# Gated cross-attention with a routed feed-forward layer: four experts parked instead of seven, three split in place, and a new order behind the attention

### What does this kernel compute?

```python
x = x + tanh(g_xattn) * attention(layernorm(x), ctx, ctx)      # projections, softmax, Wo
z = layernorm(x)
shared = swiglu(z @ sw1 + sb1) @ sw2 + sb2
probs  = softmax(z @ gate_w + gate_b)                          # 8 experts, the best 2 kept
routed = sum over the 2 of probs[e] * (swiglu(z @ rw1[e] + rb1[e]) @ rw2[e] + rb2[e])
x = x + tanh(g_ffn) * (shared + routed)
```

### Which lines change?

- Four experts (3 to 6) are parked, in units 3, 5, 7 and 9; the raw load of the next one is issued in the unit behind, after that unit's maxima. The second raw buffer goes away.
- Three experts (0 to 2) are loaded raw to their final places as the last batch's units leave them, and GpSimd splits them there.
- The blank rows are written in unit 11 instead of behind the second scatter. The blanking of the bias rows goes from GpSimd to ScalarE.
- The loads of experts 5 and 6 are issued behind the first four and the first eight tiles' loads; TensorE waits for each expert's weights by a count from the table, not for all of them ahead of the first tile.
- `r_attn(3)`, which turns the last batch's attention output, goes ahead of several routing steps on TensorE and ScalarE; ranking 1 leaves the attention and, on VectorE, it and ranking 2 stand ahead of `r_sum(3)` there. The order of the shared expert's steps changes with it.

GpSimd, before and after (diff cut):

```diff
-                elif n == 2 + LATE:
+                elif n == 10:
                     scale_bias()
+                elif n == 11:
+                    blank_rows()
...
-                elif n < 2 + LATE:
-                    stage(n - 2)
+                elif n in (3, 5, 7, 9):
+                    stage((n - 3) // 2)
+                elif n in (4, 6, 8):
+                    raw_in((n - 2) // 2)
+                elif n >= UNITS - 3:
+                    split_placed(n - UNITS + 3)
             bias_x(NB - 1)
+            split_placed(PLACED - 1)
```

```diff
+            def split_placed(e):
+                hi, lo = w_half(e, 0), w_half(e, 1)
+                raw, row = placed_raw[:, e, WCOLS:2 * WCOLS], placed_raw[:, e, 0:2 * FF]
+                pool.wait_ge(pl_ld[e], 80)
+                nc.gpsimd.tensor_tensor(raw[:, 0:2 * FF], raw[:, 0:2 * FF], row, ALU.subtract).then_inc(pl_c, 1)
+                nc.gpsimd.tensor_tensor(raw[0:P - 1, 2 * FF:4 * FF], raw[0:P - 1, 2 * FF:4 * FF], row[0:P - 1], ALU.subtract).then_inc(pl_c, 1)
+                pool.wait_ge(pl_c, 3 * e + 2)
+                nc.gpsimd.tensor_copy(hi, raw).then_inc(pl_c, 1)
+                pool.wait_ge(pl_c, 3 * e + 3)
+                nc.gpsimd.tensor_tensor(lo, raw, hi.bitcast(F32), ALU.subtract).then_inc(wl_pos, 1)
```

SyncE in the last batch and behind it:

```diff
-            sp.wait_ge(wp_st, 32 * LATE)
             for u in range(NG):
-                if u == 2:
-                    load_output(1)
                 unit_dmas(NB - 1, u, True)
                 if u:
                     sp.wait_ge(s_full, HG * KT * (UNITS - NG + u))
-                    late_weights(LATE - NG + u - 1, u - 1)
+                    place(u - 1)
                 if u == 2:
+                    load_output(1)
                     load_output(2)
             sp.wait_ge(s_full, HG * KT * UNITS)
-            late_weights(LATE - 1, NG - 1)
+            sp.wait_ge(wp_st, 32 * PARKED)
+            late_weights(PLACED)
...
             for i in range(4):
                 load_tile(i)
+            sp.wait_ge(o_taken, UNITS + 1)
+            sp.wait_ge(at_full, NB)
+            late_weights(PLACED + 2)
             store_base(2)
             store_base(3)
-            for i in range(4, TILES_R):
+            for i in range(4, 8):
+                load_tile(i)
+            late_weights(PLACED + 3)
+            for i in range(8, ZG):
+                load_tile(i)
```

TensorE and VectorE behind the attention:

```diff
-            pe.wait_ge(w_ok, EARLY)
+            r_logits(2)
             r_attn(3)
-            first(0, 0)
-            r_prefix(2)
+            r_lturn(2)
+            pe.wait_ge(w_ok, EARLY)
+            first(0, 0, (0,))
+            r_prefix(1)
+            first(0, 0, (1,))
             r_wo(3)
+            r_prefix(2)
             first(0, 1)
             first(1, 0)
             r_turn(3)
...
+            r_choose(1)
+            r_shift(2)
+            r_slots(1)
             r_choose(2)
-            r_slots(2)
-            gate(0, 0)
-            gated_low(0, 0)
             r_sum(3)
+            gate(0, 0)
+            r_slots(2)
             r_scale(3)
+            gated_low(0, 0)
             gate(0, 1)
+            r_low(3)
             gate(1, 0)
-            r_low(3)
```

More of the change, by code:

```diff
@@ L54 @@
 LATE = NE - EARLY
+PLACED = 3
+PARKED = LATE - PLACED
 UNIT = 128
@@ L79, in build @@
     acc = dram("acc", [NB * NQ + (1 + SPARES) * P, D], F32)
-    w_parts = dram("w_parts", [LATE, P, 2 * WCOLS], F32)
+    w_parts = dram("w_parts", [PARKED, P, 2 * WCOLS], F32)
     b1_rows = dram("b1_rows", [NE, 2 * FF], F32)
@@ L144, in build @@
         sb("shift", [P, QT * D + 2 * 2 * DT * BLK + DT * D + DT * BLK - YB * D + 4], F32, sZ)
-        brow2 = sb("brow2", [P, NE, D], BF16, sZ)
+        brow2 = sb("brow2", [P, NE + 1, D], BF16, sZ)
         sZ.close()
[L147 to L150, removed]
         a_in, zT0, wo_s, aT, zT1, zT2, zx012, pt, small, cmp, rank, chosen, before, held, uone, slf, slot_f, slot_u, nt2, tok, spare = (
@@ L201, in build @@
         kq = nc.alloc_sbuf_tensor_at("kq", [MROWS, NG, HG * (NK + NQ)], BF16, offset=kq_at)
+        placed_raw = nc.alloc_sbuf_tensor_at("placed_raw", [P, PLACED, 2 * WCOLS], F32, offset=kq_at)
         kst = kq[:, :, 0:HG * NK].rearrange("r u (h t) -> r u h t", h=HG)
@@ L263, in build @@
         y_taken = sem("y_taken"); base_st = sem("base_stored")
-        wp_hi = sem("staged_hi"); wp_ok = sem("staged_lo"); wp_st = sem("staged_stored"); wl_ld = sem("late_weights_in")
+        wp_hi = sem("staged_hi"); wp_ok = sem("staged_lo"); wp_st = sem("staged_stored"); wl_ld = sem("late_weights_in"); pl_ld = [sem(f"placed_in{s}") for s in range(PLACED)]; pl_c = sem("placed_chain"); wl_pos = sem("late_weights_ready")
         zg_ld = [sem(f"tile_in{s}") for s in range(ZG)]
@@ L271, in w_at @@
         def w_at(e):
-            return LU + WU * e if e < LATE else WU * (e - LATE)
+            return LU + WU * ((e + LATE - NG) % LATE) if e < LATE else WU * (e - LATE)
         def raw_of(e):
@@ L281, in w2, with w_half @@
             return wall[:, w_at(e) + 12 * part + 8:w_at(e) + 12 * part + 12]
+        def w_half(e, part):
+            return wall[:, w_at(e) + 12 * part:w_at(e) + 12 * (part + 1)].rearrange("p u c -> p (u c)")
         def g_parts(b):
@@ L305, in add_waits, with placed @@
                 tab[0:1, at:at + n], engines=(engine,), min_val=16, max_val=16 * TAB)[1]
+        def placed(engine, at, n):
+            return nc.values_load_multi_w_load_instructions(
+                tab[0:1, at:at + n], engines=(engine,), min_val=1, max_val=NE)[1]
         T_W, T_E, T_ROW, T_WAIT = NR, NR + TAB, NR + 2 * TAB, NR + 3 * TAB
@@ L448, in _, with late_weights, place @@
                 sp.wait_ge(v_st[s], 16 + 16 * NB)
-            def late_weights(e, nth):
-                if nth:
-                    sp.wait_ge(wl_ld, 16 * nth)
-                sp.dma_start(wall[:, w_at(e):w_at(e) + WU].rearrange("p u c -> p (u c)").bitcast(F32),
-                             w_parts[e]).then_inc(wl_ld, 16)
+            def late_weights(e):
+                n = e - PLACED
+                if n:
+                    sp.wait_ge(wl_ld, 16 * n)
+                    sp.sem_inc(wl_pos, 1)
+                else:
+                    sp.wait_ge(wl_pos, PLACED)
+                sp.dma_start(wall[:, w_at(e):w_at(e) + WU].rearrange("p u c -> p (u c)").bitcast(F32),
+                             w_parts[n]).then_inc(wl_ld, 16)
+            def place(e):
+                raw, row = placed_raw[:, e, WCOLS:2 * WCOLS], placed_raw[:, e, 0:2 * FF]
+                sp.dma_start(raw[0:P - 1], wexp[raw_of(e), 0:P - 1]).then_inc(pl_ld[e], 16)
+                for half in (0, 4 * FF):
+                    sp.dma_start(raw[P - 1:P, half:half + 2 * FF], wexp[raw_of(e), P - 1:P, half:half + 2 * FF]).then_inc(pl_ld[e], 16)
+                sp.dma_start(raw[P - 1:P, 2 * FF:4 * FF], b1_rows[raw_of(e):raw_of(e) + 1]).then_inc(pl_ld[e], 16)
+                sp.dma_start(row, wexp[raw_of(e), P - 1:P, 2 * FF:4 * FF].to_broadcast([P, 2 * FF])).then_inc(pl_ld[e], 16)
             def unit_dmas(b, u, last):
@@ L485, in load_output @@
                 sp.dma_start(a_in[:], attn[b]).then_inc(a_ld, 16)
-            sp.wait_ge(wp_st, 32 * LATE)
+            sp.wait_ge(fill_ok, 2)
+            spare_rows = zs[NR * REGION:SLOTS].rearrange("(k p) c -> p k c", p=P)
+            sp.dma_start(spare_rows[:, :, 0:264], fill[:, 0:264].unsqueeze(1).to_broadcast([P, SPARES, 264])).then_inc(fill_st, 16)
+            sp.dma_start(spare_rows[:, :, 264:272], spare_ids).then_inc(fill_st, 16)
+            sp.wait_ge(b1_st, 16)
             for u in range(NG):
-                if u == 2:
-                    load_output(1)
                 unit_dmas(NB - 1, u, True)
@@ L504, in _ @@
             sp.dma_start(b2_sh[0:3], b2_parts[:, NR * D:NE * D]).then_inc(b2_in, 16)
[L505 to L514, removed]
+            late_weights(PLACED + 1)
             def store_base(b):
@@ L528, in _ @@
             sp.wait_ge(brow_ok, 1)
-            sp.dma_start(brow2[0:3], b2_parts.rearrange("s (e c) -> s e c", e=NE)).then_inc(brow_ld, 16)
+            sp.dma_start(brow2[0:3, 1:1 + NR], b2_parts[:, 0:NR * D].rearrange("s (e c) -> s e c", e=NR)).then_inc(brow_ld, 16)
             store_base(1)
@@ L546, in _ @@
                 load_tile(i)
+            sp.wait_ge(o_taken, UNITS + 1)
+            sp.wait_ge(at_full, NB)
+            late_weights(PLACED + 2)
             store_base(2)
             store_base(3)
-            for i in range(4, TILES_R):
+            for i in range(4, 8):
[3 more added lines that the diff above has]
+                load_tile(i)
+            sp.wait_ge(wl_ld, 16 * PARKED)
+            sp.sem_inc(wl_pos, 1 + NE - LATE)
+            for i in range(ZG, TILES_R):
                 load_tile(i)
@@ L655, in bias_x @@
                                         ALU.add).then_inc(xb_ok, 1)
-            def raw_at(e):
-                return raw2[:] if e % 2 else wraw[:, 0]
             def last_row_at(nth):
@@ L680, in prepare @@
```

(134 more changed lines are left out.)

### What does the profiler show before the change?

The page is one execution under the profiler, slowest core; times in us unless marked ns, Lnnn a source line. Parts: engine busy times, 40 slices in busy tenths (PEclk is TensorE's granted clock), DMA queues, the critical chain, the costliest instruction groups (busy, mean ns, idle before and its releaser), DMA issues.

```text
span 715.6 us, 12642 instructions
## 1 busy us (share of the span) xinstructions
PE 636.9 (89%) x3577; PEld 327.1 (46%) x3577; DVE 483.3 (68%) x804; ACT 424.3 (59%) x842; POOL 281.4 (39%) x318
## 2 busy tenths in 40 slices
PE   4996867999989999889899999999986989999990
PEld 3774632333323223223233333336445777888870
DVE  4788786788878768668488888875785674444430
ACT  4774334777767667567477777776751424555540
POOL 2442241433754473364321033302037542556652
PEclk9999897999999999999799999999988899999995
DMA  7999889367579569569557637006058466575645
GB/s 236 350 265 381 159 276 163 68 105 124 164 148 226 182 108 218 172 94 223 143 76 103 81 61 179 4 1 236 2 196 306 160 216 148 100 110 95 95 50 139
DMA packets 83607, 110.29 MB, mean 154 GB/s; under 512 B 16798, under 2 KB 64841, under 8 KB 82604
## 3 DMA queue, kind: packets, MB, share of 16 engines
q1 hardware_dynamic: 70268, 78.34, 47.2%
q0 software_dynamic: 13296, 31.42, 17.7%
HBM read 64.19 MB, written 47.34 MB: 156 GB/s over the span
## 4 chain that ended last, share of the span: by engine, by line
PE 64%; issue 11%; DMA 8%; POOL 6%; DVE 5%; ACT 1%; another core or an unknown queue 1%; POOLq 1%; SPq 0%; ACTq 0%; DVEq 0%
PE psO L1535 15%; PE psS L1508 15%; PE psM L1490 12%; PE psH L1752 7%; DMA kq<-msb 7%; PE psY L1778 4%; POOL parts L603 3%; PE psH L1709 2%; PE psX L1603 1%; PE psX L1741 1%; PE psH L1763 1%; POOL kq L596 1%; PE psO L1578 1%; PE psM L1508 1%
## 5 line engine op out<-in xcount | busy, mean ns | idle before, releaser
L1142 DVE TENSOR_REDUCE mneg<-psM 128x1 f32<-128x1024 f32 x240 | 282.8, 1220 | 85.6 <-PE psM L1490 85.4
L876 ACT ACTIVATE pr<-psS 128x512 f32<-128x512 f32 x488 | 266.7, 595 | 118.9 <-PE psS L1508 118.9
L1508 PE MATMUL psS<-kq 99*128 99x512 bf16 x488 | 156.2, 395 | 17.2 <-DMA kq<-msb 16.6
L1535 PE MATMUL psO<-pr,vt 128*32 128x512 f32 x1024 | 140.7, 622 | 0.0
L1490 PE MATMUL psM<-kq 96*128 96x512 bf16 x480 | 129.0, 390 | 4.6 <-DVE mneg L1142 2.9
L1508 PEld LDWEIGHTS psS<-kq 99*128 99x128 bf16 x488 | 40.2, 98 | 168.8 <-ACT pr L876 126.5
L585 POOL TENSOR_TENSOR msb<-mcp,none 16x128 bf16<-16x128 f32 x16 | 6.3, 391 | 205.6 <-ACT mcp L853 205.6
L783 POOL DMA_INDIRECT acc<-ysb,ids x39 | 60.2, 1544 | 61.1 <-ACT ysb L999 42.8
L1490 PEld LDWEIGHTS psM<-kq 96*128 96x128 bf16 x480 | 47.1, 99 | 65.0 <-DVE mneg L1142 8.0
L1752 PE MATMUL psH<-wall,zgT 128*128 x234 | 60.9, 396 | 1.4 <-DVE zgT L1373 1.4
L1379 DVE TENSOR_TENSOR rg<-psH,rs 128x256 f32<-128x256 f32 x39 | 16.6, 425 | 57.1 <-ACT rs L987 49.7
(11 more groups left out here) (250 smaller groups left out, 849.1 us busy)
## 6 DMA issues: line engine op xcount, KB each, us to landing
kq<-k_parts SPq DMA_DIRECT2D x96, 128.0 KB, 7.4
wall<-w_parts SPq DMA_DIRECT2D x7, 1536.0 KB
w_parts<-wraw POOLq DMA_DIRECT2D x11, 768.0 KB, 5.1
v_pad<-vst SPq DMA_DIRECT2D x16, 512.0 KB, 8.8
vt<-v_pad SPq DMA_DIRECT2D x16, 512.0 KB, 10.7
k_parts<-parts SPq DMA_DIRECT2D x16, 384.0 KB, 6.8
kq<-q_parts SPq DMA_DIRECT2D x96, 64.0 KB, 6.7
zg<-zs SPq DMA_DIRECT2D x39, 136.0 KB, 2.5
```

The source lines that it names most:

```text
L876: nc.scalar.activation(pr[:, slot, j], score_bank(s, j), ACT.Exp, scale=SCALE).then_inc(e_done, 1)
L1142: V.tensor_reduce(mneg[:, parity, i:i + 1], psM[:, i % 2], X_AXIS, ALU.max, negate=True).then_inc(m_free, 1)
L1508: mm(score_bank(s, j), kst[:, slot, j, kt * P:(kt + 1) * P], qst[:, slot, j], start=True, stop=True).then_inc(s_full, 1)
L1535: last = mm(psO[j * VW:(j + 1) * VW, u % 2], vt[:, u, k, j * VW:(j + 1) * VW], pr[:, k % 4, j], start=(k == 0), stop=(k == KT - 1), skip_g ...
```

### What were the times without the change?

| | before |
|---|---|
| median of 3 runs | 712.44 us (711.92 to 714.17) |
| profiled execution: its time | 717.45 us |
| profiled execution: its span | 715.6 us |
| mean granted clock of TensorE in it | 0.95 |
| busy: PE, DVE, ACT, POOL | 89%, 68%, 59%, 39% |
| DMA moved | 110.29 MB, mean 154 GB/s |
| stores to `w_parts` | 11 issues seen, 768 KB each |
| loads from `w_parts` | 7 issues, 1536 KB each |

### What did the forecast say?

TensorE was taken to set the rate in the attention units, except where it waits for row maxima sent by GpSimd. The sum was 712.4 - 18 - 3 = about 691 us, 8 times in 10 between 684 and 701.

### Did it help?

Change in run time: +2.9%.

The changed kernel took 732.53 us (median of 10 runs, 730.75 to 738.7), beside 714.37 us for the kernel before in the same runs (706.0 to 718.17). The ratio is 1.0293, with a 95% interval of 1.0251 to 1.0335: it is slower by 2.9%. The ratio compares fast runs alone, so it is not the quotient of these two medians, and the profiled execution of the kernel before is one of its slow runs. The profiled execution took 735.5 us with a span of 733.7 us and a mean granted clock of 0.951; before it was 717.45 us, 715.6 us and 0.95. Over the whole span the mean clock is the same, so it does not explain the 18.1 us between the two spans.

What follows compares the result with a forecast made beforehand.

Steps and rivals of the forecast that it cites:

- Parking at half rate gives back about 18 us in the attention units: Attention units: parking four experts instead of seven, one every second unit, wins 22.2 - 4 = about 18 us.
- The three placed experts cost nothing worth a price: Last attention units: splitting three experts in place is extra work for GpSimd, which idles 19.29 us there; no price put.
- The new order behind the attention wins 3 us: Between attention and tiles: TensorE waits 9.3 us; putting the last output ahead of two rankings wins 3 us of them.
- The way to end slower: Maxima waits only move; ranking, scatters, table queue behind the last output, first tile some 6 us later: 718 us; slower 0.04.
- The tile loop stays as it is: Tile loop behind the attention: claimed unchanged, with no term in the sum.

### Why was the prediction wrong?

The prediction was 691 us (684 to 701) and faster with a chance of 0.93. The kernel took 732.53 us, 2.9% more than before. The main cause of the outcome is a load: the change fetches three experts' raw weights with DMAs of 127 rows. They moved at the rate and busy share of one of sixteen DMA engines (0.06 to 0.07, 26 to 29 GB/s); the issue of two single-row loads behind one of them took up to 19.4 us, and the load of an attention output behind those landed after 20.4 us in place of 3.4, for which TensorE waited 15.1 us. With only these loads and the single-row loads beside them cut into 128, 128, 112 and 15 rows the kernel took 718.2 us, 14.3 us less. The second cause is a signal of TensorE (the end of the turn of the last batch's normalised rows) that stayed away for 15.0 us while GpSimd issued scatters; with the third scatter put behind that signal as well the kernel took 706.4 us, another 11.8 us less and level with the kernel before (ratio 0.999, 0.994 to 1.004).

Step by step:

- **Parking at half rate gives back about 18 us in the attention units.** The mechanism was right and the size near: eight units took 188.2 us after and 210.8 before, 22.6 us less, and TensorE's granted clock over them was 1.00 in place of 0.95. I had left 1 us of wait for each of four parking units; the whole stretch ran at 23.5 us a unit, the rate that the kernel before had with nothing parked. But the reading of before came from an execution of 717.45 us, 3 us above its median, and the kernel before also ran in 701.2 us; how much it loses to these waits when it runs so fast no trace shows, so part of the 22.6 us may not have been there to win in every run. This bears on the forecast of 691 us even without the two causes: the kernel with both taken out took 706.4 us. Its profiled span is 11.4 us shorter than that of the kernel before (20 us won by the end of the attention, 6 lost again up to the first tile, 3 in the tiles), while the ratio of the times is 0.999. No run shows where the rest of the forecast gain went.
- **The three placed experts cost nothing worth a price.** This is the step that failed. I looked at the work of GpSimd, which was idle, and put "no price on it", and never at the loads that feed it. The whole diff, which is cut above, shows their shape: rows 0 to 126, then a last row by itself. Their price was 14.3 us, and it fell on a load that shares their queue. The DMA engines had room there (in the kernel before their busy share was 0.01 from 460 to 480 us), but that tells nothing of whether one transfer can use it.
- **The new order behind the attention wins 3 us.** This step failed too. The order itself costs little: with the old one put back the kernel took 730.7 us in place of 732.5, and with the loads cut anew 713.4 in place of 718.2 us. So the term had the wrong sign, by some 5 us, once the loads were out of the way. What I had not seen is that the stretch from the attention's end to the first tile would grow from 60.7 to 82.2 us: TensorE waited 15.1 us before the last batch's logits. Moving the blank rows had no term in the sum at all. With them back between the second and the third scatter, a kernel with new loads and old order fell from 713.4 to 704.4 us.
- **The way to end slower.** I had named rankings, scatters and table that queue up behind the last output, with 718 us and a chance of 0.04. The place was right for half of the loss, the mechanism was not: the scatters were not late (their first began at 532.84 us after and 530.36 before), and what came late was TensorE's signal, behind the third of them. Both causes were readable, one in the diff, the other only in a trace, and 0.04 was far too little for a change that moved five things at once.
- **The tile loop stays as it is.** Nearly: from the first tile to the end it took 126.2 us after and 122.9 before, and with the old order 123.3. These 3 us belong to the new order; which of its steps makes them I did not try.

What stays open is why the signal is late. The runs show when it comes, not what it waits for: whether GpSimd's issues or the traffic of its scatters hold it was not tried. Nor is every signal late that falls among scatters. In the kernel before, the turn's signal was on time 2.4 us after the third scatter had begun (turn over at 556.58, ScalarE on at 556.61), and in the changed kernel VectorE went on at 541.02 with an output projection that TensorE had ended at 540.91, 8 us into the scatters. With both causes taken out another signal was still 11.0 us late, so some time may be left to win there.

### What carries over to other kernels?

When a DMA is added, read its outer dimension before its bytes: here a row count of 127 moved 762 KB at the rate of one engine, and a load behind it in the queue waited. To cut one row off a tile of 128, cut by columns first, so that the large pieces keep 128 rows; that gave back 14.3 us here. And a small piece of work that stands between two long runs of scatters may be worth more than its own time: with the blank rows back there the kernel took 9.0 us less. Before such a piece is moved away, look which signals arrive in the gap.

### What did the runs show of the hardware?

- A load of 127 rows of 6 KB ran at 26 to 29 GB/s with a DMA busy share of 0.06 to 0.07. Two loads of a single row behind it took 19.38 us to issue, and one of 512 KB landed after 20.4 us in place of 3.4. The page "DMA: Bandwidth & Descriptors" of the Trainium skill says in its section "Queues, rings and completion order" that each DMA engine takes the descriptors of a queue in order; the late landing agrees with it.
- The signal of TensorE's last turn came long after the matmuls' end on the record while GpSimd issued scatters one behind the other: 15.0 us late after eight transposes in the changed kernel, 5.2 us late with the third scatter held back, on time with the loads cut anew as well. Not every signal among scatters is late: VectorE started at 541.02 on matmuls that ended at 540.91, in the midst of them. Late ones were seen in the kernel before too: a wait of ScalarE of 11.84 us ended at 553.21, in its gap between two scatters, and VectorE started at 546.75, before that gap, on matmuls that ended at 542.77.
- TensorE's clock fell in a long wait: in the changed kernel it was granted 1.00 from 540 to 550 us, while TensorE worked, and 0.50, the lower of its two levels (1.2 GHz), from 558 to 568 us, in the wait before the last logits. The first matmuls behind the wait took 1.02 us a pair, where the same pair took 0.63 us in the kernel with the signal on time.
